# One scattered tile instead of two for the early experts, with the other tiles gathered by row

## The edit

`SHARED` goes from 2 to 1 and `EARLY` from 50 to 48, so that the first 48 experts scatter to tile 0 alone, and tiles 1 to 3 get their results by 24 row gathers; the last 16 experts scatter to all four tiles. For these last experts ScalarE writes `y_high` straight from PSUM, and VectorE computes `y_low` from PSUM. Late gate matrices are loaded three in four steps from expert 1 on, instead of one per step from expert 2 on. Between attention and experts, ScalarE's one-hot matrices come after the second half's routing exponentials; GpSimd makes a dummy gather, normalises tiles 2 and 3 and scales their weights, which VectorE did before; there are fewer warming matmuls; the matching of slots to tokens is spread differently over the first steps. Cut to its core:

```diff
-EARLY = 50
-SHARED = 2
+EARLY = 48
+SHARED = 1
 GATHERED = TILES - SHARED
-LATE_FROM = 2
+LATE_FROM = 1
+SPREAD_FROM = 0 if SHARED else EARLY
@@ SyncE
             for e in range(EARLY):
                 sp.wait_ge(y_done, e + 1)
                 sp.dma_start(ye_dram[e * CAP:e * CAP + CAP, :], y_sb[e % Y_RING]).then_inc(y_out[e % Y_RING], 16)
-                late = RESERVED + e - LATE_FROM
-                if RESERVED <= late < E:
+                for late in range(RESERVED, E):
+                    if e != LATE_FROM + (late - RESERVED) * 4 // 3:
+                        continue
                     if late == E - RANK_CHUNKS * CHUNK:
                         sp.wait_ge(all_slots, 1)
                     load_gate(late, 1, gate_w_late_in[(late - RESERVED) // CHUNK])
@@ GpSimd
             pool.wait_ge(zero_stored, 32)
+            pool.indirect_dma_start(
+                out=unread, out_offset=None, in_=x.rearrange("b s h -> (b s) h"),
+                in_offset=bass.IndirectOffsetOnAxis(ap=first_token[:], axis=0),
+                bounds_check=last_token, oob_is_err=False).then_inc(unread_in, 16)
+            pool.wait_ge(rstd_done, 4)
+            for t in range(QT, TILES):
+                pool.tensor_scalar(xn[:, t, :], x_sb[:, t, :], mv[:, t, 0:1], rstd[:, t:t + 1],
+                                   ALU.subtract, ALU.mult).then_inc(xn2_pool, 1)
+            pool.wait_ge(share_done, 1)
+            for t in range(QT, TILES):
+                pool.wait_ge(logits_exped, t + 1)
+                pool.tensor_scalar(rp[:, t, :], rp[:, t, :], share[:, t:t + 1], tgates[:, 1:2],
+                                   ALU.mult, ALU.mult).then_inc(weighted_pool, 1)
...
             for c in range(ROWS):
-                rows, free_after = row_of(c)
-                pool.wait_ge(gu_mm, max(free_after, min(E, ROWS_FROM + 2 * c // 3)))
+                pool.wait_ge(gu_mm, min(E, ROWS_FROM + c // 2))
@@ TensorE, attention to experts
-            stay_warm(bank[3], 8)
+            stay_warm(bank[3], 4)
...
-            pe.wait_ge(exped, 4 * QUADS)
-            stay_warm(bank[5], 6)
             turn_x1(1)
+            stay_warm(bank[1], 2)
+            turn_x1(2)
             logits(1)
-            turn_x1(2)
+            stay_warm(bank[1], 2)
             logits(2)
-            for n in (1, 2):
-                count(n)
+            stay_warm(bank[1], 3)
+            count(1)
@@ TensorE, experts
             def scatter_of(e):
-                pe.wait_ge(scatter_done, e + 1)
-                pe.wait_ge(y_high_done, e + 1)
-                pe.wait_ge(y_low_done, e + 1)
+                pe.wait_ge(scatter_done, spread_nth(e))
+                pe.wait_ge(y_low_done, spread_nth(e))
                 for t in range(SHARED if e < EARLY else TILES):
@@
             def down_of(e):
                 pe.wait_ge(hT_done, e + 1)
-                if e >= 2:
+                if e >= EARLY + 2:
+                    pe.wait_ge(y_low_done, spread_nth(e - 2))
+                elif e >= 3:
                     pe.wait_ge(y_done, e - 1)
-                elif e == 1:
+                elif e:
+                    pe.wait_ge(y_done, e)
+                if e == 3:
                     pe.wait_ge(slots_done, SINGLES)
@@
-            stay_warm(bank[0], 5)
+            find_ranked(1)
+            stay_warm(bank[1], 2)
             for e in range(FIRST_FOUND):
                 find_slots(e)
-                stay_warm(bank[4], 2)
+                if e + 1 < FIRST_FOUND:
+                    stay_warm(bank[4], 2)
+            find_ranked(0)
@@ ScalarE
+            invert_sums(QUADS // 2 - 1)
+            for n in (1, 2):
+                keep_x1T(n)
+            spread(3, slice(QT, TILES))
+            for n in (1, 2):
+                exp_logits(n)
+            nc.scalar.preload_act_table(ACT.Silu)
             act.wait_ge(places_known, 1)
             for k in range(TOPK):
                 nc.scalar.activation(rank_place[0][:, k, :], slot1[:], ACT.Abs, bias=place8[:, k:k + 1],
                                      scale=-1.0).then_inc(distances, 1)
-            invert_sums(QUADS // 2 - 1)
...
-            for n in (1, 2):
-                keep_x1T(n)
-                spread(2 + n, tiles_of(n))
-            for n in (1, 2):
-                exp_logits(n)
-            nc.scalar.preload_act_table(ACT.Silu)
@@
                     act.wait_ge(y_mm, e + 1)
+                    if e < EARLY:
                         ...
+                    else:
+                        if spread_nth(e) > 2:
+                            act.wait_ge(scattered, spread_nth(e - 2))
+                        nc.scalar.activation(y_high[e % 2][:], y_bank(e)[:, 0:H], ACT.Copy,
+                                             scale=weight_of(e)).then_inc(y_high_act, 1)
@@ VectorE
+                    if e < EARLY:
                         ...
+                    else:
+                        dve.wait_ge(y_high_act, e - EARLY + 1)
+                        v.scalar_tensor_tensor(out=y_low[e % 2][:], in0=y_bank(e)[:, 0:H], scalar=weight_of(e),
+                                               in1=y_high[e % 2][:].bitcast(F32), op0=ALU.mult,
+                                               op1=ALU.subtract).then_inc(y_low_done, 1)
                 for c in range(ROWS):
-                    if s == min(E + 2, ROWS_FROM + 2 * c // 3 + 3):
+                    if s == min(E + 2, ROWS_FROM + 5 * c // 9 + 3):
                         add_row(c)
```

More of the change, by code:

```diff
@@ L100, in flamingo_moe @@
         eps = sb("eps", [P, 1])
+        first_token = sb("first_token", [P, 1], U32)
         one = sb("one", [P, 1])
@@ L183, in flamingo_moe @@
         past8 = take(RANKS)
+        take = carver(work, WORK)
+        take(2048)
+        unread = take(H)
         used_gates = gate_w[:].rearrange("p e n -> p (e n)")
@@ L206, in row_of @@
         def row_of(c):
-            at = (E - XE_SEMS) * XW + c * H
-            return used_gates[:, at:at + H], used_up(at + H)
+            assert XE_SEMS + c < EARLY
+            return xe_of(XE_SEMS + c)[0][:, 0:H]
         def y_bank(e):
-            return bank[0 if e % 2 else 2]
+            return bank[0 if e % 2 and e > 2 else 2]
         x_in = [sem(f"x_in{b}") for b in range(B)]
@@ L248, in flamingo_moe @@
         y_out = [sem(f"y_out{i}") for i in range(Y_RING)]
-        y_high_done, y_low_done, scatter_done, scattered = (
-            sem(n) for n in ("y_high_done", "y_low_done", "scatter_done", "scattered"))
+        y_high_done, y_high_act, y_low_done, scatter_done, scattered = (
+            sem(n) for n in ("y_high_done", "y_high_act", "y_low_done", "scatter_done", "scattered"))
         zero_built, zero_stored = sem("zero_built"), sem("zero_stored")
         row_in = [sem(f"row_in{c}") for c in range(ROWS)]
-        shared_done, out_act, out_dve, stored = sem("shared_done"), sem("out_act"), sem("out_dve"), sem("stored")
+        first_pair_done, out_act, out_dve, stored = sem("first_pair_done"), sem("out_act"), sem("out_dve"), sem("stored")
         dve_step = sem("dve_step")
@@ L286, in found_in, with spread_nth @@
         def found_in(s):
-            return {0: (5,), 1: (6,), 2: (7, 8)}.get(s, ())
+            return (FIRST_FOUND + s - 1,) if 1 <= s <= SINGLES - FIRST_FOUND else ()
         def spread_in(e):
             return e + (4 if e < 8 else 3 if e < 16 else 2)
+        def spread_nth(e):
+            return e - SPREAD_FROM + 1
         def scattered_in(e):
@@ L333, in store_weights @@
             def store_weights(n):
-                sp.wait_ge(weighted, n + 1)
+                if n == 0:
+                    sp.wait_ge(weighted, 1)
+                else:
+                    sp.wait_ge(weighted_pool, n)
                 tiles = tiles_of(n)
@@ L352, in _ @@
                     load_gate(late, 1, gate_w_late_in[(late - RESERVED) // CHUNK])
[L353 to L356, removed]
+            for t in range(1 if SHARED else 0, TILES, 2):
+                sp.wait_ge(out_dve, t - SHARED + 1)
+                sp.dma_start(out_tiles[:, t, :], xn[:, t, :]).then_inc(stored, 16)
             sp.wait_ge(stored, 16 * TILES)
@@ L409, in causal_probs @@
                     pool.wait_ge(exped, 4 * i + 2 * p + 2)
-                    for c in (0, 2):
+                    for c in (2, 0) if p == 0 else (0, 2):
                         part = probT[i % 2][:, 2 * p:2 * p + 2, c * P:c * P + P]
@@ L443, in _ @@
             for c in range(ROWS):
-                rows, free_after = row_of(c)
-                pool.wait_ge(gu_mm, max(free_after, min(E, ROWS_FROM + 2 * c // 3)))
+                pool.wait_ge(gu_mm, min(E, ROWS_FROM + c // 2))
                 pool.indirect_dma_start(
-                    out=rows, out_offset=None, in_=ye_dram,
+                    out=row_of(c), out_offset=None, in_=ye_dram,
                     in_offset=bass.IndirectOffsetOnAxis(ap=row8[:, c:c + 1], axis=0),
@@ L520, in attend @@
                 b, g, y = quad_of(i)
[L521 to L524, removed]
```

(85 more changed lines are left out.)

17 lines of the change are left out of this document (10 added, 7 removed).

## What the kernel has to compute

```python
x = x + tanh(g_xattn[0]) * xattn(layernorm(x), ctx, Wq, Wkv, Wout)   # 16 heads of 16, causal
# the expert layer, on h = layernorm(x).reshape(512, 256)
probs = softmax(h @ router_weight.T)                 # 512 x 64
topw, topi = top_k(probs, 8); topw = topw / sum(topw)
pos = place of each (token, k) in its expert's list, in order of token; dropped if pos >= 128
xe[e, pos] = h[token]                                # 64 x 128 x 256, zeros where no token
g, u = split(einsum('ech,ehf->ecf', xe, gate_up_proj))   # 256 -> 2 * 96
ye = einsum('eci,eih->ech', silu(g) * u, down_proj)      # 96 -> 256
y[token] = sum over its 8 experts of topw * ye[expert, pos]
x = x + tanh(g_ffn[0]) * y
```

## Where the time went without the edit

| | |
|---|---|
| median of 3 runs | 228.16 us (225.81 to 228.32) |
| profiled execution: its time | 222.98 us |
| profiled execution: its span | 221.2 us |
| granted TensorE clock, mean of the span | 0.997 |
| busy: TensorE matmul | 206.1 us (93%) |
| busy: VectorE | 146.9 us (66%) |
| busy: ScalarE | 111.1 us (50%) |
| busy: GpSimd | 101.1 us (46%) |
| DMA | 40.91 MB, mean 185 GB/s |

### One profiled run, no edit

How to read it: one execution, slowest core, us unless ns; L and a number is a source line. 1 busy time by engine, 2 the same in 40 slices (tenths; PEclk the granted TensorE clock), 3 DMA queues, 4 the chain that set the end, 5 groups by cost and what they waited for, 6 DMA issues and landing times.

```text
span 221.2 us, 5274 instructions
## 1 busy us (share of the span) xinstructions
PE 206.1 (93%) x1686; PEld 168.8 (76%) x1686; DVE 146.9 (66%) x471; ACT 111.1 (50%) x352; POOL 101.1 (46%) x140
## 2 busy tenths in 40 slices
PE   7989999999997675799999999999999999999983
PEld 3657776777645334688999999999999999999972
DVE  6466354575476866876676776666666667668885
ACT  2626435424673603466655566665655555544531
POOL 7201222222230075357765666667575640766610
PEclk9999999999999999999999999999999999999998
DMA  5599999999010133559989998999865651233222
GB/s 158 163 308 276 294 297 251 242 271 255 29 59 0 59 84 98 136 157 267 284 280 273 269 278 260 289 263 274 273 193 174 186 160 56 79 90 90 81 47 95
DMA packets 37678, 40.91 MB, mean 185 GB/s; under 512 B 3858, under 2 KB 35028, under 8 KB 37652
## 3 DMA queue, kind: packets, MB, share of 16 engines
q1 hardware_dynamic: 32932, 27.21, 43.1%
q0 software_dynamic: 4000, 12.85, 21.6%
q10 hardware_dynamic: 720, 0.52, 0.9%
HBM read 32.83 MB, written 7.74 MB: 183 GB/s over the span
## 4 chain that ended last, share of the span: by engine, by line
PE 83%; DVE 8%; ACT 4%; DMA 2%; issue 2%; DVEq 0%; POOLq 0%; ACTq 0%
PE bank L728 15%; PE scores L742 12%; PE bank L717 9%; PE scores L717 9%; PE scores L707 6%; PE bank L512 5%; PE bank L528 4%; PE bank L461 3%; PE scores L493 3%; PE bank L748 3%; PE bank L456 2%; PE bank L475 2%; PE scores L488 2%; DMA xe<-xn_dram,slot_token 1%; PE bank L539 1%
## 5 line engine op out<-in xcount | busy, mean ns | idle before, releaser
L435 POOL DMA_INDIRECT gate_w<-xn_dram,slot_token x56 | 56.9, 1016 | 34.2 <-issue 12.0
L728 PE MATMUL bank<-y_high,scatter 128*128 128x256 f32 x156 | 47.9, 333 | 0.3 <-DVE y_low L1243 0.3
L925 ACT ACTIVATE work<-scores,gate_w 128x256 f32<-128x256 f32 x56 | 26.6, 474 | 42.7 <-PE scores L742 42.7
L728 PE MATMUL bank<-y_low,scatter 128*128 128x256 f32 x156 | 39.7, 281 | 0.0
L742 PE MATMUL scores<-down_all,work 96*128 96x256 f32 x128 | 38.6, 382 | 0.6 <-ACT work L932 0.6
L1241 DVE CAST y_high<-work 128x256 fp32r<-128x256 f32 x64 | 21.9, 342 | 21.4 <-ACT work L925 21.0
L412 POOL TENSOR_SCALAR_AFFINE_SELECT gate_w<-gate_w 128x256 f32<-128x256 f32 x32 | 12.2, 407 | 43.4 <-ACT gate_w L836 43.4
L728 PEld LDWEIGHTS bank<-y_high,scatter 128*128 128x128 f32 x156 | 29.5, 189 | 0.8 <-issue 0.7
L728 PEld LDWEIGHTS bank<-y_low,scatter 128*128 128x128 f32 x156 | 29.5, 189 | 0.0
L1243 DVE TENSOR_TENSOR y_low<-work,y_high 128x256 fp32r<-128x256 f32 x64 | 27.3, 426 | 2.2
L1238 DVE TENSOR_SCALAR scatter<-tokens,slot_token 128x256 fp32r<-128x256 f32 (+1 forms) x64 | 25.1, 392 | 5.0 <-PE bank L728 4.8
(11 more groups left out here) (182 smaller groups left out, 318.6 us busy)
## 6 DMA issues: line engine op xcount, KB each, us to landing
ye_dram<-work SPq DMA_DIRECT2D x50, 128.0 KB, 3.7
gate_w<-_L_ffn_gate_up_proj_dram SPq DMA_DIRECT2D x8, 768.0 KB, 10.8
down_all<-in_L_ffn_down_proj_dram SPq DMA_DIRECT2D x16, 384.0 KB, 9.0
gate_w<-_L_ffn_gate_up_proj_dram SPq DMA_DIRECT2D x32, 192.0 KB, 4.3
gate_w<-xn_dram,slot_token POOLq DMA_INDIRECT x56, 4.5
x_sb<-in_x_dram SPq DMA_DIRECT2D x2, 256.0 KB, 5.0
xe<-in_L_xattn_Wq_dram SPq DMA_DIRECT2D x1, 256.0 KB, 4.1
xe<-in_L_xattn_Wout_dram SPq DMA_DIRECT2D x1, 256.0 KB, 6.4
```

What stands on the lines that cost most here:

```text
L435: pool.indirect_dma_start(out=rows, out_offset=None, in_=xn2_dram, in_offset=bass.IndirectOffsetOnAxis(ap=slot_token[:, e:e + 1], axis=0), ...
L728: last = nc.tensor.matmul(bank[6 + t // 2][:, t % 2 * H:t % 2 * H + H], scatter[e % 2][:, t * P:t * P + P], (y_high, y_low)[part][e % 2][: ...
L925: nc.scalar.activation(y_sb[e % Y_RING], y_bank(e)[:, 0:H], ACT.Copy, scale=weight_of(e)).then_inc(y_done, 1)
```

## Timing with the edit

The kernel now needs 3.4% less time.

The changed kernel took 217.43 us (median of 10 runs, 216.03 to 218.47), and the kernel before 225.86 us in the runs beside it (median of 10, 223.36 to 228.62). The ratio is 0.9663, with a 95% interval of 0.9618 to 0.9707: 3.4% faster. The profiled execution took 218.08 us, with a span of 215.9 us.

A forecast was written before the change was run, and what follows sets the result against it. TensorE was taken to set the time where the change acts most, with DMA nearest its limit. Sum: 228.2 - 10.4 - 4 + 1 + 0.5 = 214.3 us as stated; predicted 214 us, range 209 to 220.

The forecast's parts named there:

- The forecast for the whole loop: Expert loop: one scattered tile saves 11.3 us in 48 experts, two experts becoming late cost 0.9 us; net 10.4 us less.
- a share of 0.97: Expert loop: DMA, nearest its limit, would need 0.97 of a 1.65 us step for 466 KB, fitting narrowly.
- 1 us of stalls: Expert loop: small stalls from the narrow DMA fit, about 1 us in all, added to the time.
- the step that failed: Between attention and experts: rebuilt chain, normalising off VectorE and fewer placements in the first experts, 4 us less.
- 0.81 us for the dummy gather: Before the first gather's transfer: 0.81 us that the dummy gather should spend earlier.
- eight more row gathers and additions: Late experts and end: they hide under the late experts and cost perhaps 0.5 us at the end.
- the two terms that were too good: Between attention and experts 4 us less; at the end only 0.5 us more for eight row gathers and additions.
- The way to the other side: Stores queue behind gate loads, early experts stay 1.89 us, GpSimd eats the 4 us: about 229 us; slower by over 2%: 0.03.

The follow-up runs named there:

- the kernel with 16 rows: The changed kernel without the row gathers and additions of the last tile, so 16 rows instead of 24; 214.52 us against 224.89 us for the kernel before, ratio 0.9563.
- the kernel with the tile part alone: The kernel before with one scattered tile, 48 early experts, 24 row gathers and the new gate-load pace; 218.69 us against 225.43 us, ratio 0.9763.
- the one with the warming and the old slot order: The changed kernel with 13 warming matmuls and the slot search of experts 5 to 8 ordered as before; 217.67 us against 224.89 us, ratio 0.9702.

## Afterwards

### Why the prediction was right in its direction and its range, and wrong in its sum

**The main cause.** The kernel became faster because 88 of 312 scatter matmuls left TensorE's stream in the loop, and TensorE was the only engine that limited it: from expert 8 to expert 63 the kernel before took 109.19 us and the changed one 99.02 us. With the tile change alone put into the kernel before, the same stretch took 99.04 us; with everything else of the change and two scattered tiles, 108.98 us. The forecast for the whole loop was 10.4 us, from 0.47 us for four scatter matmuls less half of it in 48 experts and plus 0.47 us in two. This term was right in mechanism and size: 10.17 us. The two parts taken alone gave ratios of 0.9763 and 0.9965 to the kernel before, 0.973 when multiplied, against 0.9663 together; the interval of the first (0.9684 to 0.9841) leaves room for the difference.

**Would the other engines keep up?** The forecast feared DMA, with a share of 0.97 (its own numbers give 0.96) and 1 us of stalls. The share did reach 1.00 from 150 to 170 us, at 288 GB/s, but TensorE was busy for all 20 us of that window and its steps stayed at 1.65 us. The stall did not come.

**The stage between attention and experts: the step that failed.** The forecast took 4 us of gain: 2.14 us for taking ScalarE's one-hot matrices off the chain, 0.81 us for the dummy gather, and the rest for normalising moved off VectorE and less work in the first experts. Counted from the point where GpSimd issues the stores of the first two tiles' rows (62.78 us before, 62.65 us changed), the first real gather did start 2.07 us sooner (13.05 us against 15.12). SyncE's issues of the last stores of routing weights, which that gather must wait for, and the gather; before:

```profile
74.98 0.87 SPq L336 DMA_DIRECT2D xn_dram<-work  x2
77.90 1.07 POOL L435 DMA_INDIRECT xe<-xn_dram,slot_token  x1 [13.98 <-DMA xn_dram<-work]
```

Changed:

```profile
72.84 0.89 SPq L351 DMA_DIRECT2D xn_dram<-work  x2
75.70 1.11 POOL L465 DMA_INDIRECT xe<-xn_dram,slot_token  x1 [2.51 <-DVE slot_token L1230]
```

The stores come 2.01 us sooner, and from them to the gather it is 2.86 us against 2.92. So at this place the dummy gather gave 0.06 us and not 0.81. (The profile puts the changed kernel's wait down to a slot read; expert 0's own slots had been read by 73.1 us.)

Yet expert 0 started only 0.84 us sooner, and the first eight experts took 20.30 us instead of 17.63: from those stores to expert 8 the profile shows a loss of 1.8 us. The reason that was overlooked is TensorE's own idleness. TensorE's waits in the changed kernel from 78 to 104 us, where L736 is the turning of an expert's gathered rows:

```profile
PE scores L736 <- DMA xe<-xn_dram,slot_token: 2.9, 1, 2.9
PE scores L736 <- DMA xn<-xn_dram,slot_token: 1.6, 1, 1.6
PE scores L736 <- DMA gate_w<-xn_dram,slot_token: 1.3, 1, 1.3
```

GpSimd's gathers of experts 5, 6, 7 and 9 (start us, duration, and in brackets GpSimd's idle time before them and what ended it); L1230 and L1165 are VectorE reading found slots:

```profile
86.66 1.00 POOL L465 DMA_INDIRECT xn<-xn_dram,slot_token  x1 [4.58 <-DVE slot_token L1230]
89.47 1.00 POOL L465 DMA_INDIRECT xn<-xn_dram,slot_token  x1 [1.81 <-DVE slot_token L1230]
91.47 1.74 POOL L465 DMA_INDIRECT xn<-xn_dram,slot_token  x1 [1.01 <-DVE slot_token L1230]
...
95.33 1.00 POOL L465 DMA_INDIRECT gate_w<-xn_dram,slot_token  x1 [0.76 <-DVE slot_token L1165]
```

With the slots found sooner and warming matmuls taken out, TensorE sat idle for 2.9 us before the first gather landed. The granted clock then was 0.50, the level of 1.2 GHz, from 79.1 to 89.3 us: the gate and up matmuls of experts 1 and 2 took 1.28 us each instead of 0.65. The slots of experts 5 to 8 are found in TensorE's queue behind these matmuls, so that GpSimd issued those gathers late; TensorE waited for the rows of experts 7 and 9 (1.6 and 1.3 us). But these waits are not the clock's: with 13 warming matmuls in the 2.9 us gap the clock stayed at 1.00, the waits for rows after it still came to 3.0 us, and the first eight experts took 16.89 us. Over the first eight experts TensorE was idle for 3.5 us before, 3.6 changed and 3.7 with the warming, and busy for 14.1, 16.7 and 13.2 us: what the clock costs is slower matmuls, 3.4 us in this execution. Another execution of the same code up to expert 8 had the clock at 0.50 for only 6.8 us and took 18.31 us, and in the time of the whole kernel the warming was worth 1.6 us (ratio to the kernel before 0.9592 instead of 0.9663). The Trainium skill, in "TensorE: Matmul & The Clock Gate", section "HAM oscillation — how this bites in real kernels", says that a wait for DMA lets the clock fall and that the next burst starts cold; this trace agrees, with the 2.9 us wait, in which the clock fell to 0.50, and the matmuls behind it at that clock.

With the clock kept, the stage from those stores to expert 8 is 2.1 us shorter than before (34.91 against 37.00 us, one execution each). That is half of the 4 us forecast. Without the warming, and with two scattered tiles, the rebuild was worth 0.8 us in all (ratio 0.9965). In the profile of the changed kernel the first gather also took longer, 4.29 us from its start to landing against 3.31 us before. That is no property of the change: the same code took 3.33 us in the kernel with 16 rows. Why it varies was not tested.

**The end.** The forecast gave 0.5 us for eight more row gathers and additions. From expert 63 to the end the kernel took 15.40 us instead of 12.23. Without eight of the gathers and their additions it took 12.85 us: they cost 2.55 us, five times the term. (The same end took from 14.91 to 16.46 us in three executions, so the cost is 2 us or more.) GpSimd issues a row gather every 1.3 to 1.5 us, so that 24 of them last from 176.05 to 208 us without a pause, and six additions, 0.46 us each, stand behind the last split result on VectorE. In the changed kernel they follow each other without a wait; in the kernel with the tile part alone, and in the one with the warming and the old slot order, the last one waited for its row. The forecast let them hide under the late experts, and did not ask when the last row lands or which additions come after the last result. The other 0.6 us of the end goes with ScalarE's split of the last results: from the last expert's gate and up matmul to the last scatter matmul it is 9.24 us, against 8.51 us before and 8.69 us with the tile change alone, where VectorE splits.

**The baseline and the sum.** The sum began at 228.2 us, a median of three runs; ten runs beside the changed kernel gave 225.86. Its terms add up to 215.3 us, not to the 214.3 that it states: 12.9 us less, -5.7%, where -3.4% was measured. From 225.86 us they would have given 213.0 us. So it is partly luck that 217.43 us lies well inside the range of 209 to 220: counted from the right start, the same range would have ended at 217.7 us. The start was 2.3 us too high, and the stall of 1 us that did not come made up for a part of the two terms that were too good. The spread of the kernel before goes with the clock. Executions of the kernel before with a mean clock of 0.996 or 0.997 took 223.2 to 223.9 us, and those with 0.982 to 0.984 took 225.7 to 226.1 us; those with 0.969 or 0.970 took 227.8 to 228.8 us. Its profiled execution was like the first (0.997, 222.98 us), while that of the changed kernel was above its median (218.08 us), which is why the two profiled spans differ by 5.3 us, and the ratio stands for 7.6 us.

**The way to the other side** (stores queued behind gate loads, steps still 1.89 us) did not happen: no early step of the steady loop was above 1.66 us except the two in which two experts' results are scattered at once.

### What to carry to other kernels

Where one engine is busy without a gap in a steady loop, work taken off it can be counted in full, and the only thing to check is each other engine's total per step. At the joints between stages that count does not hold: a stage that delivers sooner leaves TensorE idle until the next transfer lands, so try warming matmuls in that gap when a rebuilt chain takes others out (here they gave 1.6 us), and look at the clock of several executions, since one does not tell. Judge a wait by what it adds: TensorE waited as long in the first eight experts with and without the lost clock. When work moves to a serial helper such as a gather queue, price its last items, from issue through landing to the last addition, and not its average load.

### What the runs showed of the hardware

- The DMA engines can be busy for a share of 1.00 over 20 us (288 GB/s) with stores, gathers and weight loads mixed, and TensorE's steps stayed at 1.65 us.
- Normalising a 128 x 256 tile took GpSimd 1.23 us (2.46 us for two) against 0.38 to 0.53 us (median 0.41) on VectorE in the kernel before. The Trainium skill, in "Trainium Architecture — The Big Picture", section "The five engines, in one table", calls GpSimd 2 times slower than VectorE in streaming elementwise work; here it was 3 times, and the measurement decides.
- The same code can lose its clock in one execution and keep it in another. The kernel with the tile part alone has the old code between attention and experts, and its mean clock from 75 to 90 us was 0.89, where the kernel before showed 1.00. The kernel with the warming matmuls had a mean clock of 0.994 to 0.997 over the span in all six of its executions, and these lie within 1.8 us of each other. With the same warming matmuls and the old order of the slot search the clock was 0.994 and 0.998 in two executions (217.2 and 217.3 us) and 0.976 and 0.975 in two others (218.0 and 218.4 us), so the warming does not keep it for certain.
- Two executions of the same code up to expert 8 had the clock at 0.50 for 10.2 us (from 79.1 to 89.3) and for 6.8 us (from 80.4 to 87.2), and took 20.30 and 18.31 us for the first eight experts.
